# Second expert layer of a ViT block with its activations stationary in four column strips, strips of the next group asked for image by image, first scores ahead of the first values

### Which function is being tuned?

```python
h = tokenise(x)                                     # 196 patches @ W.T + b, one token row, + positions
h = concatenate([cls_tok, h], axis=1)               # 64 x 198 x 128
# attention of layernorm(h), added to h
attn = einsum('bhle,bhse->bhls', Q, K) / scale
topv, top_idx = top_k(attn, 26)
attn_w = zeros.at[..., top_idx].set(softmax(topv))
h = h + (attn_w @ V) @ Wo.T + bo
# experts of layernorm(h), added to h
affinity = softmax(x @ gate_weight).transpose(0, 2, 1)
gating, index = top_k(affinity, 24)                 # 16 experts, 24 rows each
x_in = take_along_axis(x, index)
hid = gelu(einsum('bekd,edh->bekh', x_in, w1) + b1)
x_e = einsum('bekh,ehd->bekd', hid, w2) + b2
out = out.at[index].add(gating * x_e)
```

### Which lines change?

The tile HID, which holds the hidden values of the experts, gets 32 columns for each expert and image (PITCH) instead of 24; the eight columns more are zeroed once. In the second layer the hidden values of one expert and image are now the stationary operand, and the expert's weights move: the product has slots on partitions, 32 for each expert, and four experts stand in the four column strips of the array. Its result is copied straight to XS; the copy to XE and the transposes are left out. The two loads of the expert weights are issued behind the strips of the second group, and those strips are asked for in two parts, each as soon as the embedding of one image is done. The products for the first group's values move from slot 22 of step 0 to slot 1 of step 1, behind the first scores, and a first score waits only for its own head's masked queries. The bf16 remainder of the biases borrows the room of another tile, with one wait on each side.

```diff
...
     NSC = NX // EPC
-    SC = EPC * CAP
+    PITCH = 32
+    SC = EPC * PITCH
     G = 2
...
         slotv = sb("slotv", [SC, 2, G, NSC])
-        hotG = sb("hotG", [LC, R, SLOTS])
+        hotG = sb("hotG", [128, R, SLOTS])
         hotS = sb("hotS", [SC, G, NSC, L])
         XG = sb("XG", [D, NX, G, CAP])
-        HID = sb("HID", [D, NX, G * CAP])
-
-        XE = XG[:, :, :, :].rearrange("p e i k -> p (e i k)").rearrange("p (i e k) -> p i e k", i=G, e=NX)
+        HID = sb("HID", [D, NX, G, PITCH])
+
         XS = hotG[0:SC, :, :].rearrange("p r s -> p (r s)")[:, 0:G * NSC * D] \
-            .rearrange("p (i c d) -> p i c d", i=G, c=NSC)
+            .rearrange("p (a i c d) -> p a i c d", a=2, i=G, c=NSC // 2)
         Y = sb("Y", [LC, R, D])
...
+        def load_strips(eng, g, i, strips, landed):
+
+            for n in strips:
+                sh, c = divmod(n, C)
+                src = x[G * g + i, c].rearrange("(n p) w -> p n w", p=P)[:, :, sh:IMG]
+                dst = X[P * n:P * n + P, i, XPAD:].rearrange("p (n w) -> p n w", n=NP)
+                eng.dma_start(dst[:, :, 0:IMG - sh], src).then_inc(landed, 16)
+
+        STRIPS = range(SH * C)
         block = ctx.enter_context(nc.Block())
         @block.sync
         def _(sp):
-            def load_x(g):
-
-                for i in range(G):
-                    landed = x_loaded if g else x_first[i]
-                    for sh in range(SH):
-                        for c in range(C):
-                            src = x[G * g + i, c].rearrange("(n p) w -> p n w", p=P)[:, :, sh:IMG]
-                            lo = (sh * C + c) * P
-                            dst = X[lo:lo + P, i, XPAD:].rearrange("p (n w) -> p n w", n=NP)
-                            sp.dma_start(dst[:, :, 0:IMG - sh], src).then_inc(landed, 16)
-
             sp.dma_start(wload[:, :], tok_W[:, :]).then_inc(w_raw, 16)
...
             sp.dma_start(gw[:, :], gate_weight[:, :]).then_inc(experts_loaded, 16)
-            sp.dma_start(w1s[:, :, :], w1.rearrange("e d f -> d e f")).then_inc(experts_loaded, 16)
-            sp.dma_start(w2s[:, :, :], w2.rearrange("e f d -> f e d")).then_inc(experts_loaded, 16)
...
                 if s.runs(-1):
-                    sp.wait_ge(embedded, s.group(-1))
-                    load_x(s.group(-1))
+                    g = s.group(-1)
+                    for i in range(G):
+                        sp.wait_ge((half_embedded, embedded)[i], g)
+                        load_strips(sp, g, i, STRIPS, x_loaded)
+                if s.k == 0:
+                    sp.dma_start(w1s[:, :, :], w1.rearrange("e d f -> d e f")).then_inc(experts_loaded, 16)
+                    sp.dma_start(w2s[:, :, :], w2.rearrange("e f d -> f e d")).then_inc(experts_loaded, 16)
                 if s.runs(0) and s.group(0):
...
             pool.memset(ones3[:, :], 1.0)
-            pool.memset(exp_sel[:, :], 0.0)
+            pool.memset(exp_sel[:, :, :], 0.0)
             pool.memset(own_head[:, :], 1.0)
             pool.memset(eps_col[:, :], EPS)
             pool.memset(img_sel[:, :, :], 1.0)
             pool.memset(own_exp[:, :], 0.0)
             pool.memset(slot_sel[:, :, :], 0.0)
+            pool.memset(HID[:, :, :, CAP:PITCH], 0.0).then_inc(pad_ready, 1)
...
             for part in range(3):
-                pool.affine_select(out=exp_sel[:, :], in_=exp_sel[:, :], compare_op=ALU.not_equal, fill=1.0,
-                                   base=-32 * part, pattern=[[-1, NX]], channel_multiplier=1) \
+                pool.affine_select(out=exp_sel[:, :, :], in_=exp_sel[:, :, :], compare_op=ALU.not_equal, fill=1.0,
+                                   base=-32 * part, pattern=[[-1, NX], [0, PITCH]], channel_multiplier=1) \
                     .then_inc(exp_sel_step, 1)
                 pool.wait_ge(exp_sel_step, part + 1)
             pool.affine_select(out=slot_sel[:, :, :], in_=slot_sel[:, :, :], compare_op=ALU.not_equal, fill=1.0,
-                               base=0, pattern=[[CAP, EPC], [-1, SC]], channel_multiplier=1)
+                               base=0, pattern=[[PITCH, EPC], [-1, SC]], channel_multiplier=1)
...
                 dve.wait_ge(bv_folded, 2)
+                dve.wait_ge(squared, 1)
                 dve.tensor_copy(bpart[:, :, :], braw[:, :, :]).then_inc(bias_split, 1)
...
                 act.activation(r[:, 1, :], r[:, 0, :], ACT.Exp, scale=-0.5).then_inc(exped, 1)
+
+            def values(p, g):
+
+                act.wait_ge(v_done, g + 1)
+                act.wait_ge(pv_done, past(g - 1))
+                for b in range(2):
+                    dst = VP[p][:, :, :, b * E:b * E + E].rearrange("p r (j b) e -> p r j b e", b=2)[:, :, :, b, :]
+                    src = (pA if g else pD[0])[0:LC, 0:R * D].rearrange("p (r j b e) -> p r j b e", r=R, b=2, e=E)[:, :, :, b, :]
+                    ins = act.activation(dst, src, ACT.Copy)
+                ins.then_inc(v_copied, 1)
...
                                    bias=bcol[:, 1:2]).then_inc(k_copied, 1)
-                if t == 21 and s.runs(0):
-                    p, g = s.parity(0), s.group(0)
-                    act.wait_ge(v_done, g + 1)
-                    act.wait_ge(pv_done, past(g - 1))
-                    for b in range(2):
-                        dst = VP[p][:, :, :, b * E:b * E + E].rearrange("p r (j b) e -> p r j b e", b=2)[:, :, :, b, :]
-                        src = (pA if g else pD[0])[0:LC, 0:R * D].rearrange("p (r j b e) -> p r j b e", r=R, b=2, e=E)[:, :, :, b, :]
-                        ins = act.activation(dst, src, ACT.Copy)
-                    ins.then_inc(v_copied, 1)
+                if t == 21 and s.runs(0) and s.group(0):
+                    values(s.parity(0), s.group(0))
+                if t == 2 and s.k == 1:
+                    values(s.parity(1), 0)
                 if t in (18, 20) and s.runs(3):
                     g, i = s.group(3), t // 2 - 9
                     act.wait_ge(xg_done, G * g + i + 1)
-                    act.wait_ge(xs_done, past(G * g))
+                    act.wait_ge(m1_done, past(2 * g))
                     act.activation(XG[:, :, i, :], pD[i][:, 0:SLOTS].rearrange("p (e k) -> p e k", e=NX), ACT.Copy) \
...
                         act.wait_ge(m2_done, past(2 * g))
-                        act.activation(HID[:, NX // 2 * a:NX // 2 * (a + 1), :],
-                                       pD[a][:, 0:SLOTS].rearrange("p (e k) -> p e k", e=NX // 2),
+                        act.activation(HID[:, NX // 2 * a:NX // 2 * (a + 1), :, 0:CAP],
+                                       pD[a][:, 0:SLOTS].rearrange("p (e i k) -> p e i k", e=NX // 2, i=G),
                                        ACT.Gelu_apprx_tanh).then_inc(gelu_made, 1)
...
                     act.wait_ge(m2_done, 2 * g + a + 1)
-                    act.wait_ge(xs_done, past(G * g))
-                    act.activation(XE[:, :, NX // 2 * a:NX // 2 * (a + 1), :].rearrange("p i e k -> p e i k"),
-                                   pD[a][:, 0:SLOTS].rearrange("p (e i k) -> p e i k", e=NX // 2, i=G),
-                                   ACT.Copy).then_inc(xe_copied, 1)
-                if t == 8 and s.runs(4):
-                    g = s.group(4)
-                    for i in range(G):
-                        act.wait_ge(xs_done, G * g + i + 1)
-                        act.wait_ge(y_done, past(g))
-                        act.activation(XS[:, i, :, :], pD[i][0:SC, 0:NSC * D].rearrange("p (c d) -> p c d", c=NSC),
-                                       ACT.Copy).then_inc(xs_copied, 1)
+                    act.wait_ge(y_done, past(g))
+                    act.activation(XS[:, a, :, :, :],
+                                   pD[a][0:SC, :].rearrange("p (i c d) -> p i c d", i=G, c=NSC // 2),
+                                   ACT.Copy).then_inc(xs_copied, 1)
                 if t == 23 and s.runs(2):
...
                     ins = pe.matmul(dst, ident[0:LC, 0:LC], posb[:, c, :], start=False, stop=True)
+                if n == R // G * (QS + 1) - 1:
+                    ins.then_inc(half_embedded, 1)
                 if n == R * (QS + 1) - 1:
...
                 if q.kind == "full":
+                    if q.group == 0 and q.img == 0:
+                        pe.wait_ge(q_masked, q.head + 1)
                     pe.matmul(dst[:, 0:L], qm[:, q.img, q.head, 0:128], k[:, q.img, :], start=True, stop=True) \
...
-            def experts(layer, a, part, src, done):
-
-                w = (w1s, w2s)[layer]
+            def hidden(a, part):
+
                 if part == 0:
-                    pe.matmul(pD[a][:, 0:SLOTS], bias3[:, layer, :],
-                              exp_sel[:, NX // 2 * a:NX // 2 * (a + 1)].rearrange("p (e k) -> p e k", k=1)
-                              .broadcast_to([96, NX // 2, G * CAP]),
+                    pe.matmul(pD[a][:, 0:SLOTS], bias3[:, 0, :],
+                              exp_sel[:, NX // 2 * a:NX // 2 * (a + 1), 0:1].broadcast_to([96, NX // 2, G * CAP]),
```

(79 more changed lines are left out.)

### Where does the old version spend its time?

How to read it: one execution, slowest core, us unless ns; L and a number is a source line. 1 busy time by engine, 2 the same in 40 slices (tenths; PEclk the granted TensorE clock), 3 DMA queues, 4 the chain that set the end, 5 groups by cost and what they waited for, 6 DMA issues and landing times.

```text
span 2142.0 us, 52001 instructions
## 1 busy us (share of the span) xinstructions
PE 1903.8 (89%) x13675; PEld 1596.2 (75%) x13675; DVE 1988.0 (93%) x9923; ACT 1203.4 (56%) x4332; POOL 1383.6 (65%) x2244
## 2 busy tenths in 40 slices
PE   3677998899999988999999998999999999999988
PEld 2456787777877777877777787877777787787777
DVE  1999999999999999999999999999999999999910
ACT  1344556565565656566666565665656556565542
POOL 3245676766677667667676766767676667676653
PEclk9677889999999899999998989999899999988765
DMA  9643234454333444442335444323444433340000
GB/s 137 80 58 55 30 49 64 64 64 53 50 48 48 59 64 64 56 61 42 48 52 64 64 62 55 54 42 47 64 64 64 54 50 50 48 58 13 5 5 8
DMA packets 152687, 113.61 MB, mean 53 GB/s; under 512 B 13562, under 2 KB 148072, under 8 KB 152392
## 3 DMA queue, kind: packets, MB, share of 16 engines
q1 hardware_dynamic: 152392, 110.30, 38.1%
HBM read 90.98 MB, written 6.49 MB: 46 GB/s over the span
## 4 chain that ended last, share of the span: by engine, by line
DVE 73%; PE 8%; issue 8%; POOL 2%; DVEq 1%; ACT 0%; POOLq 0%
DVE left L749 40%; DVE top L738 31%; PE pD L1121 3%; DVE idxu L696 2%; PE pA L1051 1%; PE pS L1089 1%; POOL prob L638 1%; PE pT L1348 1%; PE pD L1336 1%; PE pO L1222 0%; POOL hotG L613 0%; PE pD L1323 0%; PE pO L1259 0%; DVEq L730 0%; DVEq L746 0%
## 5 line engine op out<-in xcount | busy, mean ns | idle before, releaser
L749 DVE MATCH_REPLACE8 left<-top,left 128x198 f32<-128x198 f32 x2400 | 805.9, 338 | 0.2 <-issue 0.2
L638 POOL TENSOR_TENSOR prob<-left,ex 128x198 f32<-128x198 f32 x800 | 476.0, 606 | 496.0 <-DVE left L749 339.3
L738 DVE MAX8 top<-left 128x8 f32<-128x198 f32 x2400 | 730.7, 342 | 0.0
L1032 ACT ACTIVATE ex<-pS,nmax 128x198 f32<-128x198 f32 x800 | 296.0, 423 | 187.4 <-DVE left L749 181.4
L1348 PE MATMUL pT<-ident,prob 128*99 128x128 f32 x1600 | 358.6, 312 | 35.0 <-POOL prob L638 34.0
L1024 ACT ACTIVATE nmax<-top 128x2 f32<-128x2 f32 (+1 forms) x384 | 79.8, 208 | 506.5 <-issue 408.3
L1348 PEld LDWEIGHTS pT<-ident,prob 128*99 128x99 f32 x1600 | 243.8, 183 | 130.7 <-POOL prob L638 58.5
L1089 PE MATMUL pS<-KT,QM 128*128 128x198 f32 x1024 | 272.0, 391 | 56.8 <-ACT ex L1032 55.7
L1051 PE MATMUL pA<-tokWT,X 126*99 126x128 f32 (+1 forms) x1280 | 281.9, 365 | 27.8 <-DMA X<-in_x_dram 27.8
L1051 PEld LDWEIGHTS pA<-tokWT,X 126*99 126x99 f32 (+1 forms) x1280 | 266.8, 282 | 29.7 <-issue 14.4
L749 DVE MATCH_REPLACE8 left<-top,pS 128x198 f32<-128x198 f32 x800 | 272.4, 343 | 0.0
(11 more groups left out here) (182 smaller groups left out, 3341.2 us busy)
## 6 DMA issues: line engine op xcount, KB each, us to landing
X<-in_x_dram SPq DMA_DIRECT2D x192, 150.1 KB
X<-in_x_dram SPq DMA_DIRECT2D x192, 149.3 KB
X<-in_x_dram SPq DMA_DIRECT2D x192, 148.5 KB
HR<-Hs SPq DMA_DIRECT2D x32, 198.0 KB
out_dram<-Y SPq DMA_DIRECT2D x32, 198.0 KB
QM<-QT SPq DMA_DIRECT2D x248, 24.8 KB, 1.9
PT<-in_L_tok_W_dram SPq DMA_DIRECT2D x1, 294.0 KB, 3.1
PT<-in_L_ffn_b_dram SPq DMA_DIRECT2D x6, 8.0 KB
```

What stands on the lines that cost most here:

```text
L638: pool.tensor_tensor(prob[:, q.buf, :], left[:, q.buf, :], ex[:, q.buf, :], ALU.mult) \
L738: dve.max(top[:, q.t, at:at + 8], src).then_inc(top_found[r], 1)
L749: dve.match_replace(left[:, q.buf, :], what, src, TAKEN).then_inc(taken[r], 1)
L1032: act.activation(ex[:, q.buf, :], pS[q.bank][:, q.cols], ACT.Exp, bias=nmax[:, q.t:q.t + 1]) \
```

### How fast was the old version?

| what | value |
|---|---|
| median of three runs | 2142.92 us (2141.09 to 2143.06) |
| profiled execution, its time | 2143.68 us |
| profiled execution, its span | 2142.0 us |
| VectorE (DVE) busy | 1988.0 us, 93% |
| TensorE (PE) matmul busy | 1903.8 us, 89% |
| TensorE weight load (PEld) busy | 1596.2 us, 75% |
| GpSimd (POOL) busy | 1383.6 us, 65% |
| ScalarE (ACT) busy | 1203.4 us, 56% |
| chain that ended last, by engine | DVE 73%, PE 8%, issue 8%, POOL 2% |
| granted TensorE clock, mean | 0.89 |

### What was predicted before the run?

VectorE was taken to set the time between the first scores and last tile, leaving gains only at start and end: 2142.9 - 3.9 - 1.0 - 11.1 = 2127; predicted 2127.5 us, range 2122 to 2137.

### Did it help?

The edit saved 0.88% of the run time.

| | before | after |
|---|---|---|
| median of four runs | 2142.73 us (2141.09 to 2143.06) | 2123.51 us (2121.11 to 2125.88) |
| ratio | | 0.9912, 95% interval 0.9895 to 0.9929 |
| profiled execution, its time | 2143.68 us | 2122.01 us |
| profiled execution, its span | 2142.0 us | 2120.3 us |

What follows compares the result with a forecast made beforehand.

Steps and rivals of the forecast that it cites:

- the first scores: Start: first scores no longer wait for all eight masked queries and the values; VectorE's first search gains 1.0 us.
- the gap at the start: VectorE's 3.94 us stand behind scores, awaiting the second group's strips; strips some 6 us earlier close it, -3.9 us.
- The end: After VectorE's last tile, steps chain through TensorE; cheaper layer, no copy, no transposes: -11.1 us over three steps.
- the last three steps: Steps ending the kernel: -5.2 us in the last, -3.4 and -2.5 in the two before, where routing and GpSimd share the chain.
- the layer was mis-sized: Second expert layer, last step: product 3.6 us in strips, about 0.3 more for a wider bias product; 2.7 us saved.
- Leaving out the copy and the transposes: Last step: ScalarE copy of 0.58 us and transposes of 1.95 us drop out of the chain, within its -5.2 us.
- the four strips overlap: Second expert layer: four column strips assumed to work at once, as in the attention product's 2.80 us for 32 passes.
- counter-case: Strips do not overlap: 0.21 us per pass, layer 13.7 us, TensorE overtakes VectorE, about 2155 us; chance of slower 0.04.
- a cheaper layer buys nothing between the tiles: Mid-kernel, VectorE sets the time, busy 61.90 of 62.00 us; a cheaper second expert layer there gains nothing.
- The terms: Forecast savings added up: 3.9 us for the start gap, 1.0 for first scores, 11.1 for the end.

### Why was the prediction right, and where a step of it failed?

The time of 2123.51 us lies in the stated range of 2122 to 2137, near its lower end. The main cause of the 19.2 us is the second expert layer: with everything else of the change in place and only this layer as before, the kernel took 2135.76 us against 2143.24, so by difference the layer accounts for some 11.7 us and the loads with the first scores for 7.5; with the layer changed alone it gave 10.7. In the traces the layer pays almost wholly behind the last tile: from there to the end it takes 102.9 to 103.5 us in four traces with the old layer, and 92.9, 92.9 and 94.1 in three with the new. Before, TensorE has most of the chain there, and the layer's steps are in it one after the other.

The 21.7 us between the two profiled executions come out as 2.3 for earlier images of the first group, 0.4 for the first scores, 3.7 for the gap at the start, 3.5 for waits between the tiles, 10.6 for the end and 1.2 in small pieces.

- *The end was forecast at -11.1 us and came to -10.6, but the three steps share it otherwise, so that the sum fits is in part luck.* Forecast for the last three steps were -2.5, -3.4 and -5.2; measured between the copies of the output tile Y that end each step were -0.8, -4.0 and -5.7. In the first step TensorE now gets early to the attention's scaling and stands 1.38 us for the tile rwide that GpSimd makes for it; then the second half of the attention product takes 2.67 us instead of 1.48: it runs at a mean granted clock of 0.53, where before, without a pause of TensorE ahead of it, it ran at 1.00. The other traces agree: with the layer in strips TensorE pauses there 1.03 and 3.03 us, and this half runs at 0.70 and 0.50; with the old layer it does not pause, and the half runs at 1.00 in all four. No run changed the pause alone. In the second step the layer has left the chain after: TensorE stands 2.03 us for GpSimd's hotS before the output products.
- *In the last step the layer was mis-sized, and the clock made up for it.* The layer was put at 4.5 us and takes 5.29 (7.2 before): four bias products of 0.2 to 0.3 us instead of two of 0.3, and 63 ns for a pass of 128 columns instead of the 57 worked out from the attention product. Leaving out the copy and the transposes gave 2.5 us as forecast. The output products gained 1.3 us that was not forecast (7.5 to 6.2 us): their passes reach the higher clock earlier (a mean of 0.74 over them against 0.60), 1.07 us for eight in the second row against 1.71.
- *The forecast that the four strips overlap was right, and the danger otherwise was underrated.* With all four experts in one strip the same 16 passes take 3.40 us instead of 1.01 and the kernel 2214.07 us, where the prediction's counter-case had about 2155. Its price of 0.21 us for a pass was right (3.40 / 16); what it had too small is VectorE's waiting, which comes in nearly every step, 81.3 us in all. The Trainium skill, "TensorEngine Tiling (Array Packing)", section Tiling Modes, has column tiles of 32 work independently and in parallel; by this case's 3.4 times the trace agrees. The gain doesn't hang on the order: with two products in a row on each strip 16 passes take 1.03 us.
- *The step that failed: that a cheaper layer buys nothing between the tiles.* It was read from one stretch of 62 us in which VectorE was busy 61.90 us. Elsewhere VectorE did wait. In the trace before, these waits for scores come to 3.5 us in five places, four of them for the affinities, which TensorE transposes among the last products of the second layer; one follows 16 us in which TensorE was busy 15.86 us at a mean clock of 0.57. Every trace with the old layer has such waits (3.5, 1.8, 1.4 and 1.3 us), and no trace with the layer in four strips has any between 100 us and the last tile, though the low clock is there too: TensorE was busy 8.00 of 8 us at 0.50 from 1600 us on before, and a wait of 0.65 us followed; the same from 1592 us on after, and none did. In one strip, with a dearer layer, the waits come to 81.3 us. So TensorE is close behind VectorE there, and what the layer costs decides whether the low clock is felt. The price is 1 to 3.5 us, different from execution to execution.
- *The gap at the start was right.* VectorE's stand of 3.94 us, behind the second group's strips, was forecast to close, with the strips some 6 us earlier; they come 7.2 us earlier and 0.27 us are left. With the moved loads alone the gap is 0.38 us and the kernel 5.7 us faster.
- *The first scores were put at 1.0 us; this holds for them alone, and under a condition not stated.* Alone they shorten the way from the embedding of the second image to the first search by 0.96 us, and the one run of 2142.42 us shows no gain, since the wait for the strips grows. In the changed kernel that way is only 0.44 us shorter (19.97 us against 20.41), and with loads and first scores together 0.58.
- *What the sum lacked.* The terms make -16.0 us and the predicted time stands at -15.4, against -19.2. The waits for scores are 1 to 3.5 us of that. In the profiled execution after, the first group's images also came 1.7 and 2.3 us earlier; the first of them is there before any load that was moved is issued, so the change can't be named as its cause, and for the second it stays open. Image 0 came at 20.4 to 21.6 us in three traces with the old loads and at 19.8 to 20.5 in five with the new; whether that is chance stays open.

What is not settled besides: changed alone, the layer gave 10.7 us where the trace's end and waits make 12 to 14. In that profiled execution, the slowest of five that spread over 6.3 us, the second group's strips landed at 71.55 us, and the gap at the start was 12.31 us instead of 3.94, which takes away 8.4 us. Whether the layer's tiles slow that load down or it varies by itself stays open; with the loads moved, its 18 parts took 16.55 us to issue beside the new layer and 16.66 beside the old, which speaks against the tiles.

### What carries over to other kernels?

One full window of the engine that sets the time doesn't show that it never waits: ask for its waits over the whole span, and see what TensorE does in the stretches of low clock before them, since here a stage that is off the path at the higher clock came onto it at the lower. A product with few rows per expert and a transpose behind it can be turned round, with the rows stationary in column strips and the weights moving: it saves the transposes and a copy, and here it pays only because the strips overlap: all in one strip, the kernel took 2214.07 us. A gain at the start of a pipeline counts only if the next thing it waits for comes earlier too, so measure the two parts together as well as alone.

### What did the runs show of the hardware that was not expected?

- Four column strips overlap in either order of the products that was run: 16 passes of 128 columns take 1.01 us with the strips in turn, 1.03 us with two products in a row on each, and 3.40 us all on one strip, at a granted clock of 0.50 each time.
- The same 18 loads of a group's strips, in the same order, took 14.51 us to issue in one execution and 22.44 in another (the kernel with the layer changed alone), and the first product that needs them began at 71.55 us of the span instead of 64.87.
- Work that follows a short pause of TensorE met a lower clock: the same half of the attention product took 1.48 us at a granted clock of 1.00 before and 2.67 us at 0.53 after, 1.7 us behind a pause of 1.38 us that the kernel before had not. Two more traces with such a pause (1.03 and 3.03 us) show 0.70 and 0.50, three more without it 1.00; that the pause is the reason is not shown.
